# A fixed order for eight steps of attention on TensorE, and the small products in column tiles

## The edit

TensorE's steps follow one string of 77 letters, walked once for each pair of heads: S is a score product, c a chunk, P a step's products with the values, J a unit, T the turn of the next pair's maxima. The old loop had one pattern for every two steps. Units in the steps are now computed in four column tiles, the turn in one; the turn's maxima are split in two f32 pieces by VectorE instead of three bf16 pieces by GpSimd, and the stack has 50 rows instead of 51. The copy of a finished pair's output is placed by the count of scores. The second batch's statistics and normalisation move from the opening to the first steps after it, the squares of the styled weights from the steps to the opening, and the units of the output weights go first. The first styles are turned into columns by TensorE; they were loaded as columns.

```diff
-HEAD_ROWS, MAX_ROWS = 48, 3
+HEAD_ROWS, MAX_ROWS = 48, 2
...
+ORDER = ("SScPcSSccSJScSccSPcSSSccPScSSccPScScJcSScScPSccSJScSccPTcScSJccSSScPcScSPcSc")
+FIRST_UNIT = 1
...
-        TURN_AT = 6
-        SQUARES_STEP = 10
+        NORM_STEP = STEPS
...
+            if what == "P":
+                n_values += 1
+                if n_values > 0 and n_values % STEPS == 0:
+                    copy_ahead[n_scores] = n_values // STEPS - 1
...
-            events += [(block_step(BLOCKS * p + BLOCKS - 1) + 1.0, "max", p) for p in range(PAIRS)]
...
+            def split_max(p, q):
+
+                i = p % 2
+                dve.wait_ge(chunk_taken, q + 1)
+                nc.vector.tensor_reduce(nm[:, i].rearrange("p h (f q) -> p h f q", f=2),
+                                        mx[:, i].rearrange("p (f k q h) -> p h f q k", f=2, k=C, h=2),
+                                        AX.X, ALU.max, negate=True).then_inc(negmax_ready, 1)
+                dve.wait_ge(negmax_ready, p + 1)
+                if p >= 2:
+                    dve.wait_ge(bank_filled, index[("turn", p - 2)] + 1)
+                nc.vector.tensor_scalar(mpc[:, i, :, HI].bitcast(I32), nm[:, i].bitcast(I32), 12, 12,
+                                        ALU.logical_shift_right, ALU.logical_shift_left).then_inc(msplit_own, 1)
+                dve.wait_ge(msplit_own, p + 1)
+                nc.vector.tensor_tensor(mpc[:, i, :, LO], nm[:, i], mpc[:, i, :, HI], ALU.subtract).then_inc(negmax_split, 1)
...
-            events += [(block_step(6) + 0.1, "stats", 2), (block_step(8) + 0.1, "stats", 3)]
+            events += [(1.1, "stats", 2), (3.1, "stats", 3)]
...
-                if unit == ("qk", 1, Q, 3):
-                    norm_apply(2)
-                if unit == ("qk", 1, K, 1):
-                    norm_apply(3)
...
+                if unit[0] == "st" and unit[2:] == (0, 0) and unit[1] in range(NORM_STEP, NORM_STEP + TB):
+                    norm_apply(TB + unit[1] - NORM_STEP)
...
+                    if at in copy_ahead:
+                        copy_output(copy_ahead[at])
...
+            def column_product(bank, pairs, n_col=H):
+
+                for a, (left, right) in enumerate(pairs):
+                    for row in range(0, P, 32):
+                        last = nc.tensor.matmul(ps[row:row + 32, bank, 0:n_col], left[:, row:row + 32], right,
+                                                start=(a == 0), stop=(a == len(pairs) - 1), tile_position=(0, row))
+                return last
...
-                    last = nc.tensor.transpose(ps[0:2 * MAX_ROWS * TB, bank].bitcast(BF16)[:, 0:P],
-                                               mpc[:, p % 2].rearrange("p h c t -> p (h c t)"), identb[:])
+                    last = nc.tensor.matmul(ps[0:2 * MAX_ROWS * TB, bank, 0:P], mpc[:, p % 2].rearrange("p h c t -> p (h c t)"),
+                                            identf[:], start=True, stop=True, tile_position=(0, 0))
...
-                if a % STEPS == TURN_AT and a // STEPS + 1 < PAIRS:
-                    fill(index[("st", a, 0, 0)] - 1)
...
+            for p, what in itertools.product(range(PAIRS), ORDER):
+                if n_scores == 4 * LAG:
+                    break
+                if what == "S":
+                    scores(*divmod(n_scores, 4))
+                    n_scores += 1
+                if what == "c":
+                    next_chunks(n_chunks, 1)
+                    n_chunks += 1
+                if what == "P":
+                    values_of(n_values, (0, 1))
+                    n_values += 1
+                if what == "J":
+                    if 0 <= n_units < len(rest):
+                        fill(index[rest[n_units]])
+                    n_units += 1
+                if what == "T" and p + 1 < PAIRS:
+                    fill(index[("turn", p + 1)])
```

More of the change, by code:

```diff
@@ L1 @@
+import itertools
 from contextlib import ExitStack
@@ L65, in cond_attention @@
         MAX_BANKS, ST_BANK, ST_BANKS, PV_BANK = 3, 3, 4, 7
-        OPEN_BANK, SUM_BANK, IDLE_BANK = 4, 0, 1
+        OPEN_BANK, SUM_BANK, IDLE_BANK, COLUMN_BANK = 4, 0, 1, 2
         X = sb("X", [P, NT, H], F32)
@@ L106, in cond_attention @@
         nm = sb("nm", [P, 2, 2, TB], F32)
-        nmr = sb("nmr", [P, 2, 2, 2, TB], F32)
-        mpc = sb("mpc", [P, 2, 2, MAX_ROWS, TB], BF16)
+        mpc = sb("mpc", [P, 2, 2, MAX_ROWS, TB], F32)
         mT = sb("mT", [2 * MAX_ROWS * TB, 2, P], F32)
@@ L152, in cond_attention @@
         TURN_AFTER = BLOCKS + 2
-        TURN_AT = 6
-        SQUARES_STEP = 10
-        rest = [("xt", t) for t in range(TB // 2, TB)] + [("qk", 2, m, n) for m in (Q, K) for n in range(2 * C)]
+        NORM_STEP = STEPS
+        rest = [("wu", i, b) for b in range(B) for i in range(2)] + [("m", b, o) for b in range(B) for o in range(HH)]
+        rest += [("xt", t) for t in range(TB // 2, TB)] + [("qk", 2, m, n) for m in (Q, K) for n in range(2 * C)]
         rest += [("v", t) for t in range(TB, NT)] + [("qk", 3, m, n) for m in (Q, K) for n in range(2 * C)]
[L158 to L161, removed]
+        rest += [("skip", t) for t in range(TB)] + [("att", t) for t in range(TB)]
         LAG = ALL - (BLOCKS + LEAD) // 2 + 1
@@ L166, in cond_attention @@
         banked.append(("turn", 0))
-        for v in range(ALL):
-            p, s = divmod(v, STEPS)
-            if s == TURN_AT and p + 1 < PAIRS and v < LAG:
-                banked.append(("turn", p + 1))
[L171 to L176, removed]
+        step_of = {unit: (FIRST_BESIDE + n - BLOCKS - LEAD) / 2 for n, unit in enumerate(beside_first)}
+        turn_step, copy_ahead = {0: -2.0}, {}
+        n_scores, n_values, n_units = 0, -2, -FIRST_UNIT
+        for p, what in itertools.product(range(PAIRS), ORDER):
+            if n_scores == 4 * LAG:
+                break
+            if what == "S":
+                v, i = divmod(n_scores, 4)
+                banked.append(("st", v, i // 2, i % 2))
+                n_scores += 1
[5 more added lines that the diff above has]
+                if 0 <= n_units < len(rest):
+                    banked.append(rest[n_units])
+                    step_of[rest[n_units]] = n_scores / 4
+                n_units += 1
+            if what == "T" and p + 1 < PAIRS:
+                banked.append(("turn", p + 1))
+                turn_step[p + 1] = n_scores / 4
+        for v in range(LAG, ALL):
+            banked += [("st", v, c, hd) for c in range(C) for hd in range(2)]
+            if v == LAG and PAIRS - 1 not in turn_step:
+                banked.append(("turn", PAIRS - 1))
+                turn_step[PAIRS - 1] = v + 1.0
+        LAST_TURN_LATE = turn_step[PAIRS - 1] == LAG + 1.0
+        copy_ahead[4 * (ALL - STEPS + 1)] = PAIRS - 2
         index = {unit: n for n, unit in enumerate(banked)}
@@ L188, in cond_attention @@
         LAST_OPEN_USER = max(n for n in range(OPEN) if bank_of[n] == PV_BANK)
-        step_of = {unit: v for v, unit in beside.items()}
-        step_of.update({unit: (FIRST_BESIDE + n - BLOCKS - LEAD) / 2 for n, unit in enumerate(beside_first)})
+        scale_ahead = {round(4 * step_of[unit]) - 8 + 2 * i: unit[1:] for i, unit in enumerate(rest[:2 * B])}
         def taken(eng, *unit):
@@ L225, in spread_step @@
         def spread_step(g):
-            return max(STEPS * PG * (g + 1) - (0 if g < G - 1 else STEPS) + 5.5, qk_step(G - 1, K) + 3.0)
+            ready = max(STEPS * PG * (g + 1) - (0 if g < G - 1 else STEPS) + 5.5, qk_step(G - 1, K) + 3.0)
+            if g == G - 1:
+                return ready
+            return next(turn + 0.5 + 0.5 * g for turn in sorted(turn_step.values()) if turn + 0.5 >= ready)
         block = ctx.enter_context(nc.Block())
@@ L242, in weights @@
                 sp.dma_start(Wr[:, w], w_in[w].rearrange("(a p) h -> p a h", p=P)).then_inc(w_loaded[w], 16)
+            styles(0, 0, s1_spread)
             tokens(0)
-            styles(0, 0, s1_spread)
             weights(Q)
@@ L248, in _ @@
             weights(V)
-            styles(1, 0, s1_spread)
             tokens(2)
@@ L330, in _ @@
                 store_pieces(0, m)
-            events = [(STEPS * p - 1.7, "mrow", p) for p in range(PAIRS)]
+            events = [(turn_step[p] + 0.3, "mrow", p) for p in range(PAIRS)]
             events += [(block_step(0) + 0.1 * p, "stacks", p) for p in range(1, PG)]
-            events += [(STEPS * (p - 3) + 0.3, "stacks", p) for p in range(PG, PAIRS)]
+            events += [(max(STEPS * (p - 3) + 0.3, qk_step(p // PG, K) + 3.1), "stacks", p) for p in range(PG, PAIRS)]
             events += [(qk_step(g, m) + 3.0, "pieces", (g, m)) for g in range(1, G) for m in (Q, K)]
-            events += [(STEPS * 3 - 1.6, "x", b) for b in range(B)]
+            events += [(turn_step[4] + 0.4, "x", b) for b in range(B)]
             events += [(STEPS * (p + 1) + 1.5, "output", p) for p in range(PAIRS - 1)]
@@ L436, in shift @@
```

(133 more changed lines are left out.)

54 lines of the change are left out of this document (3 added, 51 removed).

## What the kernel has to compute

```python
# x: (2, 1024, 256) f32; cond: (2, 512); five weights 256 x 256; 16 heads of 16
s1, s2 = cond[:, :256], cond[:, 256:]
h = layernorm(x * s1[:, None, :])                     # over the 256 channels
dc = lambda w, s: rsqrt(einsum('oi,bi->bo', w**2, s**2) + 1e-8)
q = heads(h @ wq.T * dc(wq, s1)); k = heads(h @ wk.T * dc(wk, s1))
v = h @ wv.T * dc(wv, s1) * s2
attn = softmax(q @ k^T / sqrt(16))                    # 1024 x 1024 for each head and batch
o = merge(attn @ heads(v))
return x + (o @ ww.T) * dc(ww, s2) + (v @ wu.T) * dc(wu, s2)
```

## The kernel as it stood

| | before |
|---|---|
| median of three runs | 473.81 us (471.05 to 476.65) |
| the profiled execution | 470.01 us, its span 467.9 us |
| TensorE busy | 428.1 us, 91% |
| VectorE busy | 357.6 us, 76% |
| ScalarE busy | 330.6 us, 71% |
| GpSimd busy | 79.7 us, 17% |
| from 200 to 250 us: TensorE, VectorE, ScalarE busy | 47.20, 42.34, 41.54 us |

### Its profile

The page is one execution under the profiler, slowest core; times in us unless marked ns, Lnnn a source line. Parts: engine busy times, 40 slices in busy tenths (PEclk is TensorE's granted clock), DMA queues, the critical chain, the costliest instruction groups (busy, mean ns, idle before and its releaser), DMA issues.

```text
span 467.9 us, 9274 instructions
## 1 busy us (share of the span) xinstructions
PE 428.1 (91%) x3570; PEld 218.1 (47%) x3570; DVE 357.6 (76%) x601; ACT 330.6 (71%) x664; POOL 79.7 (17%) x141
## 2 busy tenths in 40 slices
PE   4879989999999999999999999999999999999887
PEld 3635544444444444444444444444444443334345
DVE  6568897888878788889888888888887879991024
ACT  2321457798878777878789887878787778888660
POOL 6305180000602000002020203021212112000000
PEclk9998997999999999999999999999999999999899
DMA  7427916120437230303334414011030320000013
GB/s 209 129 50 279 190 43 251 35 48 9 141 125 241 105 80 10 74 8 71 148 71 162 100 23 107 19 43 41 16 91 15 94 85 25 4 13 3 18 46 101
DMA packets 22257, 38.85 MB, mean 83 GB/s; under 512 B 5546, under 2 KB 14250, under 8 KB 22214
## 3 DMA queue, kind: packets, MB, share of 16 engines
q1 hardware_dynamic: 20342, 36.95, 28.3%
q10 hardware_dynamic: 1872, 1.31, 1.1%
HBM read 19.92 MB, written 14.93 MB: 74 GB/s over the span
## 4 chain that ended last, share of the span: by engine, by line
PE 68%; DVE 10%; ACT 6%; issue 5%; DMA 4%; POOL 3%; SPq 2%; ACTq 0%; POOLq 0%
PE ps L909 22%; PE ps L859 14%; PE ps L879 14%; PE ps L787 13%; DVE mx L573 7%; ACT prob L726 3%; PE ps L918 3%; ACT ob L669 2%; DMA Wr<-in_L_cond_q_weight_dram 2%; SPq L300 1%; DMA den<-denominators 1%; DMA qst<-mT 1%; PE ps L782 1%; DMA denominators<-ob 1%; PE ps L852 1%
## 5 line engine op out<-in xcount | busy, mean ns | idle before, releaser
L573 DVE TENSOR_REDUCE mx<-ps 128x1 f32<-128x512 f32 x512 | 322.3, 684 | 61.0 <-PE ps L879 58.3
L726 ACT ACTIVATE prob<-ps 128x512 f32<-128x512 f32 x512 | 274.3, 604 | 64.0 <-PE ps L859 59.9
L879 PE MATMUL ps<-kst,qst 48*128 48x512 f32 x512 | 165.0, 445 | 6.5 <-DVE mx L573 4.8
L859 PE MATMUL ps<-qst,kst 51*128 51x512 f32 x512 | 167.0, 461 | 1.2 <-DMA qst<-mT 1.0
L909 PE MATMUL ps<-prob,vv 128*32 128x256 f32 x2048 | 141.5, 389 | 12.7 <-ACT ob L669 10.9
L879 PEld LDWEIGHTS ps<-kst,qst 48*128 48x128 f32 x512 | 74.6, 187 | 60.6 <-DVE mx L573 46.7
L859 PEld LDWEIGHTS ps<-qst,kst 51*128 51x128 f32 x512 | 71.9, 186 | 55.1 <-ACT prob L726 49.1
L909 PEld LDWEIGHTS ps<-prob,vv 128*32 128x32 f32 x2048 | 53.5, 109 | 74.9 <-ACT prob L726 24.4
L457 POOL TENSOR_TENSOR mpc<-nm,zeros 128x16 bf16<-128x16 f32 x16 | 3.5, 220 | 215.8 <-DVE nm L579 215.8
L787 PE MATMUL ps<-xT,WT 128*128 128x256 f32 (+1 forms) x112 | 34.5, 433 | 0.6 <-DVE xT L551 0.4
L787 PEld LDWEIGHTS ps<-xT,WT 128*128 128x128 f32 x112 | 19.1, 189 | 12.9 <-issue 10.3
(11 more groups left out here) (73 smaller groups left out, 225.2 us busy)
## 6 DMA issues: line engine op xcount, KB each, us to landing
qst<-q_pieces SPq DMA_DIRECT2D x30, 192.0 KB, 3.6
kst<-k_pieces SPq DMA_DIRECT2D x30, 192.0 KB, 4.4
q_pieces<-hi SPq DMA_DIRECT2D x4, 1024.0 KB, 4.1
k_pieces<-hi SPq DMA_DIRECT2D x4, 1024.0 KB, 4.9
X<-in_x_dram SPq DMA_DIRECT2D x4, 512.0 KB, 8.1
q_pieces<-lo SPq DMA_DIRECT2D x4, 512.0 KB, 5.0
k_pieces<-lo SPq DMA_DIRECT2D x4, 512.0 KB, 6.7
X<-in_x_dram SPq DMA_DIRECT2D x2, 1024.0 KB, 8.2
```

Of the source, the lines that this page charges most:

```text
L573: nc.vector.tensor_reduce(mx[:, p % 2, 2 * r + hd:2 * r + hd + 1], ps[:, q % MAX_BANKS], AX.X, ALU.max).then_inc(chunk_taken, 1)
L726: last = nc.scalar.activation(prob[:, v % 4, c, hd], ps[:, bank], ACT.Exp, scale=SCALE)
L859: last = nc.tensor.matmul(ps[:, bank], kst[rows(hd, ROWS), p % SLOTS, s * P:(s + 1) * P].bitcast(F32R), qst[rows(hd, ROWS), p % SLOTS, c * ...
L879: nc.tensor.matmul(ps[:, q % MAX_BANKS], qst[rows(hd, HEAD_ROWS), p % SLOTS, qt * P:(qt + 1) * P].bitcast(F32R), kst[rows(hd, HEAD_ROWS), ...
```

## Timing with the edit

The kernel now needs 4.2% less time.

The changed kernel takes 453.88 us (median of four runs, 451.46 to 456.89) against 475.23 us (471.05 to 481.61) for the kernel before, measured beside it: 21.4 us less, a ratio of 0.958 with a 95% interval from 0.946 to 0.970. The profiled execution took 451.46 us with a span of 449.7 us, where the span before was 467.9 us.

The account below looks back on a forecast made before the run. The prediction took TensorE to set the pace in the steps. Turn 9, copy 5 and opening 5, less 3 us for VectorE, made 16 us, from 473.81 to about 458 us, 8 times in 10 between 446 and 468.

Parts of the forecast that it names:

- That TensorE sets the pace in the steps: Steps: TensorE busy 47.20 of 50 us, chain 68% on it; time comes off where it idles or changes its tiling.
- The turn: Turn of the maxima: VectorE split, later place and same tiling save 0.6 us for each of some 15 turns, 9 us.
- That tiling counts at the turn: At the turn: standing right behind products in the same tiling is part of the 0.6 us saved each time.
- The copy: Finished pair's copy, one exponential earlier on ScalarE: half of TensorE's wait goes, by estimate 5 us over 16 pairs.
- The opening: Second batch's statistics and normalisation leave the opening's chain and move under TensorE's steps: 4 to 5 us less.
- Units in column tiles: Units in the steps: column tiles should cost what the values cost now, so nothing was counted for them.
- The feared 0.4 us more for each unit: Strongest way to the other side: quadrupled instructions add 0.4 us per unit, 21 us over 52 units, ending at about 479 us.
- The sum: Whole kernel: turn 9, copy 5 and opening 5, less 3 for VectorE, give 16 us, from 473.81 to about 458 us.
- The 3 us taken back for VectorE's extra work: VectorE: two small operations for each pair, and the statistics in the first steps, cost 3 us of the gain.

## Looking back

### Why the prediction was right, and where a term was off

The forecast was 458 us, 446 to 468, by 16 us less; 453.88 us was measured, 21.4 less. The main cause of the gain is the order of two things in the steps: the turn of the maxima, moved behind the products with the values, and the copy of a finished pair's output, moved one exponential earlier. In the kernel before, the two alone brought 453.48 us from 475.46, where the whole change brought 453.88 from 475.23. In the steady steps, which the clock of the opening does not touch, they took 1.73 us off a pair of heads and the whole change 1.90.

- That TensorE sets the pace in the steps, so that time comes off where it idles: right. Over ten pairs of heads, at full granted clock, its idle time fell from 13.0 to 0.6 us. Each wait had delayed everything behind it in one fixed sequence. Its busy time fell there as well, from 233.6 to 227.0 us, and for that part the forecast had only a word on changes of tiling.
- The turn, forecast at 0.6 us for each pair, 9 us: right in direction, too small, and put down partly to the wrong thing. The forecast credited the faster split on VectorE. With split and column tile alone, in the old place, the kernel took 477.27 us, no gain: the chunk ahead of the turn then waited 0.49 us for VectorE as the turn had waited 0.49 us for GpSimd, and the turn itself grew from 0.15 to 0.34 us. With the place alone, GpSimd's slow split left as it was, it took 460.16 us, 15.3 less, and a pair 0.93 us less: 0.48 of idle and 0.45 of busy time. What the sum left out is what the turn did to its neighbours: in the old place it split a run of six products and left one score alone, which took 0.42 us between the turn and the values.
- That tiling counts at the turn: not shown. Behind the values the turn took 0.17 us over the whole array and 0.20 in a column tile. TensorEngine Tiling (Array Packing) of the Trainium skill, section Key Properties, says that a change of tiling mode drains TensorE. The trace agrees in so far as the weight load of a score or chunk right behind a block of values stands idle for 0.41 us. But a turn next to a block of values adds little to that drain, in either tiling.
- The copy, forecast to give back half of the 8.0 us that TensorE waited for it in 12 pairs, 5 us in all: right in mechanism, half in size. The copy alone took the kernel from 475.46 to 464.16 us, 11.3 less, and no such wait was left between 100 and 400 us. The half was a guess; the timeline had the answer. ScalarE had idled 0.34 us for a score made after the pair's last products and then took 0.6 us for it, before the copy; once the copy went first, it ended 0.3 us before it was needed. PSUM — Partial Sum Buffer of the Trainium skill, section Engine vs sequencer instructions, calls ScalarE's queue strictly first in, first out. The trace agrees: the copy waited behind that exponential though its own input was ready.
- The opening, forecast at 4 to 5 us less because the second batch's statistics and normalisation would leave the chain and run under TensorE's steps: wrong, and this is the step that failed. They were on the chain again in their new place. Of the statistics, 1.32 and 0.38 us lie on it from 73.33 us, between VectorE's first reductions of the steps; the normalisation lies on it for 1.75 us ahead of the first finished pair's copy, as it had for 1.76 us in the opening. With both put back in the opening, the kernel took 450.80 us, not more, and the first finished pair was copied out at 101.70 us, not later than the 103.64 of the change at the same mean clock. That a thing leaves the chain says nothing as long as its new place is not looked at.
- Units in column tiles, forecast at no gain: nearly right. With the units over the whole array again a pair took 0.16 us more, 22.92 for 22.76. The feared 0.4 us more for each unit did not come, although each has four times the instructions.
- The sum, 9 + 5 + 5 - 3 = 16 us: near the 21.4 measured in part by luck, because misses offset each other. Turn and copy, forecast at 14 us, took 22.0 us off together; the opening, forecast at 5, gave no gain that shows. The 3 us taken back for VectorE's extra work were not measured by themselves.

What stays open: of the 1.90 us saved for a pair, the two places make up 1.73 and the column tiles of the units about 0.16. What the new string does beyond that, and what the opening's other moves do (the squares of the weights, the first styles turned by TensorE), was not tried by itself. Idle and busy times of TensorE rest on ends of products that the profile models.

### What to carry to other kernels

On an engine that runs one fixed sequence, look at each odd job that comes once in a while (a turn, a copy that frees a bank) and ask what stands next to it: who must finish first in the other engine's queue, and which run of pairing products it cuts. Moving such a job by one place brought 11 and 15 us here. Giving the turn's split to VectorE, which had the pieces ready a microsecond early, brought nothing in the old place, because TensorE waits for VectorE as well. A faster producer on an engine with time to spare was not tried. Before crediting work moved off the chain, look at what sets the pace where it lands.

### What was not expected of the hardware

In the opening of every profile here TensorE's granted clock fell to half (1.2 instead of 2.4 GHz) for some stretches. In the two shown, TensorE had stood idle shortly before, busy for only 0.86 and 0.65 us of 2.00. In the kernel after (windows of 2 us: TensorE's busy time, granted clock, DMA share, GB/s):

```profile
58.00:60.00 2.00, 0.86 (x3) 1.00 0.03 8
60.00:62.00 2.00, 2.00 (x8) 0.66 0.00 0
...
74.00:76.00 2.00, 0.93 (x5) 0.50 0.25 100
...
80.00:82.00 2.00, 2.00 (x22) 0.72 0.00 0
82.00:84.00 2.00, 2.00 (x39) 1.00 0.00 0
```

In the kernel before:

```profile
64.00:66.00 2.00, 0.65 (x3) 1.00 0.02 6
...
68.00:70.00 2.00, 2.00 (x12) 0.65 0.18 74
...
74.00:76.00 2.00, 2.00 (x14) 0.65 1.02 408
76.00:78.00 2.00, 1.90 (x23) 1.00 0.72 285
```

The stretch lasted from about 61 to 81 us in the one profile and from 69 to 75 in the other, with TensorE shown as busy for all of it, but for 1.1 us near 75 us in the kernel after. The scatter between runs goes with it: the kernel before ran in 470.73 us at a mean granted clock of 0.985 and in 476.79 at 0.964. The profile of before had a lucky opening (0.985, against 0.970 after), which fits that the two spans differ by 18.2 us and the medians by 21.4: a run of the kernel before at 0.970 took 474.3 us, 22.8 more than the profiled run after.
